# First image's attention maxima moved four units earlier across a group boundary of the qkv stage

## What was changed

A constant `EARLY = 4` shifts the maxima: those of heads 0 to 3 of image 0 now follow units 14 to 17 of the third group, and unit j of the fourth group is followed by maximum j + 4. The turning of the finished maxima and their negation come four units earlier too. The operands of image 0 are loaded in the second group, between its two writes of relative rows, and those of images 1 and 2 one place earlier in the third. The hardware loop over the second and third groups is written out on TensorE and VectorE; ScalarE and GpSimd keep theirs.

```diff
+EARLY = 4
...
+            def load_image(b):
+                load_operands(b, b, 0)
+                load_operands(b, b, 1)
+
             for it in range(B // QB):
                 write_heads(it)
-                if it == B // QB - 2:
-                    load_operands(0, 0, 0)
-                    load_operands(0, 0, 1)
+                if it == 2:
+                    load_image(1)
                 if it == B // QB - 1:
                     sp.wait_ge(z_drained, 1)
                     load_maxima(0, 0)
-                for d in range(2):
-                    write_rel(it, d)
-                    if it == B // QB - 2:
-                        load_operands(1 + d, 1 + d, 0)
-                        load_operands(1 + d, 1 + d, 1)
+                write_rel(it, 0)
+                if it == 1:
+                    sp.wait_ge(qk_out, QK_OUT)
+                    for d in range(2):
+                        sp.wait_ge(rel_out[d], REL_OUT)
+                    load_image(0)
+                if it == 2:
+                    load_image(2)
+                write_rel(it, 1)
...
                         if not following:
-                            first_maximum(j)
+                            first_maximum(j + EARLY)
                         elif not first and j == 1:
...
                     if not following:
-                        first_maximum(j)
-                    elif j in (REL_UNIT + 3, REL_UNIT + 4):
+                        first_maximum(j + EARLY)
+                    elif it == B // QB - 2 and j >= UNITS - EARLY:
+                        first_maximum(j - UNITS + EARLY)
+                    if following and j in (REL_UNIT + 3, REL_UNIT + 4):
                         low_parts(n_hi, it * 2 + 4, 1, in_T[1], n_lo, j == REL_UNIT + 3, j == REL_UNIT + 4)
...
-            with dve.Fori(1, B // QB - 1, 1) as it:
+            for it in range(1, B // QB - 1):
                 inputs(it, True)
...
-                    if j == HEADS + 2 and not following:
+                    if j == HEADS + 2 - EARLY and not following:
                         negate(0, 0)
...
                 if j == 0:
+                    pe.wait_ge(n_lo, CHUNKS - 1)
                     pe.wait_ge(k_const, 16 * 2 * RING)
...
                         if not following:
-                            first_maximum(QK_UNITS * u + QK + g)
+                            first_maximum(QK_UNITS * u + QK + g + EARLY)
+                            if QK_UNITS * u + QK + g == HEADS + 1 - EARLY:
+                                pe.wait_ge(n_lo, CHUNKS + 1)
+                                maxima_rows(0, 0, 0)
...
                     if not following:
-                        first_maximum(j)
-                        if j == HEADS + 1:
-                            pe.wait_ge(n_lo, CHUNKS + 1)
-                            maxima_rows(0, 0, 0)
+                        first_maximum(j + EARLY)
+                    elif it == B // QB - 2 and j >= UNITS - EARLY:
+                        first_maximum(j - UNITS + EARLY)
                     elif j == REL_UNIT + 1:
                         chunk_transposes(it * 2 + 3, 1)
...
-            with pe.Fori(1, B // QB - 1, 1) as it:
+            for it in range(1, B // QB - 1):
                 inputs(it, True)
```

More of the change, by code:

```diff
@@ L1809, in inputs @@
                         if not following:
-                            first_maximum(QK_UNITS * u + m)
+                            first_maximum(QK_UNITS * u + m + EARLY)
                     if first and u == 0:
```

## The program it belongs to

```python
    def _L1_conv_ref(x, qkv_w, qkv_b, proj_w, proj_b, rel_pos_h, rel_pos_w):
        ...
        qkv = x.reshape(b, hw, dim) @ qkv_w + qkv_b
        ...
        rel_h = jnp.einsum('bhwc,hkc->bhwk', r_q, Rh)
        rel_w = jnp.einsum('bhwc,wkc->bhwk', r_q, Rw)
        attn_bias = (rel_h[:, :, :, :, None] + rel_w[:, :, :, None, :]).reshape(b * nH, hw, hw)
        attn = jnp.einsum('bqd,bkd->bqk', q, k) * scale + attn_bias
        attn = jax.nn.softmax(attn, axis=-1)
        out = jnp.einsum('bqk,bkd->bqd', attn, v)
```

## Baseline

| | |
|---|---|
| time, median of 3 runs | 732.42 us (731.65 to 736.4) |
| profiled execution, its own time | 730.8 us |
| its span | 729.0 us |
| TensorE busy | 676.8 us (93%) |
| VectorE busy | 507.6 us (70%) |
| ScalarE busy | 450.0 us (62%) |
| GpSimd busy | 314.8 us (43%) |
| share of the chain that ended last: maxima load (`qa<-negm`) | 4% |
| the same: maxima reductions L1077 | 2% |
| the same: relative-position products L1837 | 2% |

### Profiler output for the unedited kernel

How to read it: one execution, slowest core, us unless ns; L and a number is a source line. 1 busy time by engine, 2 the same in 40 slices (tenths; PEclk the granted TensorE clock), 3 DMA queues, 4 the chain that set the end, 5 groups by cost and what they waited for, 6 DMA issues and landing times.

```text
span 729.0 us, 17428 instructions
## 1 busy us (share of the span) xinstructions
PE 676.8 (93%) x6083; PEld 440.9 (60%) x6083; DVE 507.6 (70%) x1254; ACT 450.0 (62%) x812; POOL 314.8 (43%) x420
## 2 busy tenths in 40 slices
PE   7998686698987999999999999999999999999997
PEld 4877354466676566666666556565555665666654
DVE  5888799988888788888888554555555555556443
ACT  5765799956763767677777754545454544454442
POOL 6528326663776334444331033433334343434332
PEclk9989799999999999999999999999999999999999
DMA  8600000026578444444442000000000000000000
GB/s 236 147 1 1 0 1 0 0 49 204 174 223 249 135 129 126 135 121 112 116 115 56 5 1 1 23 1 23 1 22 0 22 0 22 0 5 16 0 24 22
DMA packets 58250, 45.92 MB, mean 63 GB/s; under 512 B 6415, under 2 KB 50255, under 8 KB 58195
## 3 DMA queue, kind: packets, MB, share of 16 engines
q1 hardware_dynamic: 56380, 40.99, 19.7%
q0 software_dynamic: 1824, 4.33, 2.1%
HBM read 28.40 MB, written 15.73 MB: 61 GB/s over the span
## 4 chain that ended last, share of the span: by engine, by line
PE 62%; DVE 18%; issue 6%; ACT 6%; DMA 4%; POOL 2%; SPq 1%; DVEq 1%; ACTq 0%; POOLq 0%
PE S L1962 12%; PE Z L1994 9%; PE S L1994 7%; PE Z L1877 4%; PE T L1780 4%; DMA qa<-negm 4%; PE S L1753 3%; PE S L1865 3%; DVE mx L1077 2%; PE Z L1753 2%; PE S L1650 2%; PE S L1999 2%; PE S L1837 2%; PE S L1888 1%; POOL turned L718 1%
## 5 line engine op out<-in xcount | busy, mean ns | idle before, releaser
L794 POOL TENSOR_TENSOR hl<-hf,hh 128x512 f16<-128x512 f32 x96 | 111.0, 1157 | 197.7 <-ACT hh L1564 197.7
L1077 DVE TENSOR_REDUCE mx<-T 128x2 f32<-128x512 f32 x192 | 124.9, 688 | 23.7 <-PE T L1780 23.1
L1564 ACT ACTIVATE hh<-hf 128x512 f16<-128x512 f32 x96 | 60.5, 630 | 81.5 <-DVE hf L1280 81.5
L1962 PE MATMUL S<-wdown,hh 128*128 128x192 f16 x744 | 86.9, 246 | 0.0
L1527 ACT ACTIVATE prob<-S 128x512 f32<-128x512 f32 x128 | 72.4, 592 | 22.6 <-PE S L1865 21.3
L1994 PE MATMUL S<-T,wgu 128*128 128x512 f16 x336 | 79.4, 379 | 0.2
L1994 PE MATMUL Z<-T,wgu 128*128 128x512 f16 x336 | 79.6, 379 | 0.0
L1780 PE MATMUL T<-ka,qa 112*128 112x256 f16 x384 | 74.5, 275 | 2.9 <-DVE mx L1077 1.5
L1280 DVE TENSOR_TENSOR hf<-Z,sg 128x512 f32<-128x512 f32 x48 | 33.0, 687 | 53.2 <-ACT sg L1560 52.9
L1962 PEld LDWEIGHTS S<-wdown,hh 128*128 128x128 f16 x744 | 63.1, 98 | 8.4 <-issue 5.9
L1280 DVE TENSOR_TENSOR hf<-S,sg 128x512 f32<-128x512 f32 x48 | 33.1, 690 | 50.2 <-ACT sg L1560 50.2
(11 more groups left out here) (287 smaller groups left out, 1442.6 us busy)
## 6 DMA issues: line engine op xcount, KB each, us to landing
qk_rows<-qk SPq DMA_DIRECT2D x12, 512.0 KB, 5.0
qk_rows<-rel SPq DMA_DIRECT2D x8, 512.0 KB, 3.7
qa<-qk_rows SPq DMA_DIRECT2D x32, 128.0 KB, 2.8
qa<-qk_rows SPq DMA_DIRECT2D x16, 256.0 KB, 3.5
x<-in_x SPq DMA_DIRECT2D x8, 384.0 KB, 5.5
out<-x SPq DMA_DIRECT2D x7, 384.0 KB, 2.6
qk_rows<-rel SPq DMA_DIRECT2D x8, 256.0 KB, 4.5
qa<-qk_rows SPq DMA_DIRECT2D x32, 64.0 KB, 2.7
```

The costliest lines, as they stand in the source:

```text
L794: gp.tensor_tensor(hl[:, e % 2, m, :], hf[:, m, :], hh[:, e % 2, m, :], ALU.subtract).then_inc(h_lo, 1)
L1077: dve.tensor_reduce(mx[:, o, :, h], m_ring[h % 2].rearrange("p (t k) -> p t k", t=2), AX.X, ALU.max).then_inc(m_drained, 1)
L1564: act.activation(hh[:, e % 2, m, :], hf[:, m, :], ACT.Copy).then_inc(h_hi, 1)
L1962: last = pe.matmul(d_bank[half][:, t * C:(t + 1) * C], h[:, e % 2, m, tok], wdown[:, w, e, m, :], start=(k == m == 0), stop=(k == 2 and m ...
```

## A guess before measuring

The prediction took a full VectorE in the fourth group, then the first score's wait for the negated maxima, as bounds. It summed 1.2 + 0.8 + 0.5 + 0.5 = 3.0 us, less 0.4, and expected 729.8 us, between 726 and 733.

## Timing with the edit

Change in run time: -0.52%.

| | before | after |
|---|---|---|
| time, median of 22 runs each | 731.47 us | 727.02 us |
| ratio, 95% interval | | 0.9948 [0.9928, 0.9969] |
| profiled execution, its own time | 730.8 us | 726.79 us |
| its span | 729.0 us | 725.0 us |
| first score starts (span time) | 235.88 us | 232.73 us |

The kernel became 0.5% faster. The difference of the two spans, 4.0 us, is nearly complete at the second image's first score (3.84 us); what follows only carries it along. The timeline of the changed kernel at the handover, to be read beside the earlier trace rows: the last writes of the qk rows, the load of the negated maxima and the first score.

A forecast was written before the change was run, and what follows sets the result against it.

The forecast's parts named there:

- The bounds: VectorE busy for all 7.60 us before the handover; then the first score waits for negated maxima, TensorE idle 3.37 us.
- the load to land in time: At the handover the maxima load, ready about 2 us sooner and not behind ten operand loads, lands by TensorE's last unit.
- Four maxima moved to the end of the third group: VectorE is nearly full there too, so they push the fourth group's start by 4 x 0.6 = 2.4 us.
- What the fourth group's units that lose their maximum give back: Four units become bound by TensorE's 0.74 us each (2.96 us for four), so only about 1.8 us come back.
- TensorE's last unit: At the fourth group's end, claimed to end near 234 us instead of 232.5.
- The first score: At the handover, claimed to start near 234.7 us, giving 1.2 us.
- The clock: Behind the handover, with almost no idle time, the granted clock should stay up instead of 0.51, worth 0.8 us.
- Writing out the hardware loops over the second and third groups: Saves VectorE's address arithmetic, 0.5 us, and may remove TensorE's stop in the first group, counted at 0.5 us.
- TensorE's unexplained stop in the first group: TensorE's 2.08 us without a cause, which unrolling may or may not remove; a quarter was counted, 0.5 us.
- The 0.4 us for later relative-position writes: Deduction of 0.4 us from the summed gain of 3.0 us, for relative-position writes coming later.

## Afterwards

### Why the prediction was right on the time and wrong on the way to it

The main cause is the order of SyncE's queue, which issues all these transfers one behind the other. With nothing changed but that order the kernel took 727.48 us, a ratio of 0.9954 [0.9934, 0.9973], against 0.9948 [0.9928, 0.9969] for the whole change (727.02 us from 731.47). In the kernel before, SyncE issued the last writes of q and k rows at 228.03 us, because ten loads of image 2's operands were in front of them, and 2.1 us behind them the load of the negated maxima, for which the first score of attention waits. The DMA engines were full (busy share 1.01) and 5.73 us passed from the load's issue to the first score. With the new order alone the writes left 7.6 us ahead of the load, the engines were busy for 0.48 of the time, and 3.78 us passed, although the load itself was issued no earlier in the stage (23.05 us behind the start of the last products of the third of the stage's four groups, before 23.18 us). Moving only five of those operand loads behind the maxima load gave 3.27 us, with image 0's operand loads untouched, so the shorter wait does not need them moved. That kernel's time does not decide by itself: 730.65 us against 731.82, a ratio of 0.9975 [0.9949, 1.0001], as the moved loads were then late for another product. With the new order alone TensorE's idle time ahead of the first score was 1.30 us instead of 3.37, and the granted clock behind it 1.00 instead of 0.51; the next image's first score came 9.84 us behind the first and not 10.88.

The Trainium skill, "DMA: Bandwidth & Descriptors", section "Queues, rings and completion order", says that each DMA engine takes the descriptors of one issuing engine's ring in ring order. The times from the load's issue to the score that waited for it agree. With the writes 2.1 us ahead of the load (before, and with only the hardware loops over the second and third groups written out) it was 5.73 and 5.56 us. With 5.1, 6.9 and 7.6 us between them (five loads moved, the whole change with the negation of the maxima put back to its old place, the new order alone) it was 3.27, 3.76 and 3.78 us. No run here tells a wait in the ring from a wait for the shared bandwidth.

Step by step, with times of one profiled execution of each kernel:

- The bounds (a full VectorE in the fourth group, a late maxima load behind ten operand loads) were named rightly. But the prediction took the load to land in time because it is ready about 2 us sooner and because the ten loads are gone, and did not weigh the two: the new order alone was enough. The load was issued 2.82 us sooner.
- Four maxima moved to the end of the third group were to delay the fourth by 2.4 us. It started 1.94 us later (209.77 to 211.71), while the third group's last products had begun 0.40 us sooner: 2.34 us. Right.
- What the fourth group's units that lose their maximum give back was put at 1.8 us. The group took 22.74 us before and 20.75 us after: 1.99 us. Nearly right.
- TensorE's last unit was put near 234 us. It ended at 232.46 us. This is the first mis-sized term: the prediction's own 2.4 - 1.8 leaves 0.6 us, which makes 233.1 us and not 234. The other 0.65 us are the 0.40 us by which everything began sooner and 0.25 us in the two terms.
- The first score was put at 234.7 us, a gain of 1.2 us. It came at 232.73 us, a gain of 3.15 us. This is the step that failed. It followed from the late last unit and from 0.7 us put behind it, for which no reason was given; the profile has 0.26 us. The gain at the handover is nearly the whole idle time of 3.37 us.
- The clock was put at 0.8 us. From the first score to the turning of the second image's maxima it took 242.86 - 235.88 = 6.98 us before and 238.99 - 232.73 = 6.26 us after: 0.72 us, with the clock at 1.00 after. Right in size, though VectorE's waits in that stretch are part of it too.
- Writing out the hardware loops over the second and third groups was put at 0.5 us for address arithmetic and 0.5 us for TensorE's unexplained stop in the first group. Alone it gave a ratio of 1.0016 [0.9996, 1.0036], no gain. In its trace the stop was 1.31 us shorter and the groups behind it 0.32 us faster, so both terms are there, but the first score was 0.98 us later than before: SyncE's queue, which issued without a gap, took 2.84 us longer over the same transfers. The step failed in its path: the time saved was taken to reach the end, though the first score waited for SyncE's queue. What the loops are worth once that queue is relieved was not measured apart.
- The 0.4 us for later relative-position writes did not show: SyncE began the last four of these writes at 231.46 us, before at 231.66.

Too little was counted at the handover (1.2 us for 3.15) and too much for the loops (1.0 us for nothing), and the two errors cancelled in part. The sum stayed below what was measured: 2.6 us predicted, 4.45 us between the medians. That the time fell within the stated range owes something to this and to the range's width: 726 to 733 us holds the unchanged kernel's 731.47 us as well.

The earlier maxima and the written-out loops together bring little on top of the new order: from the start of the third group's last products to the second image's first score the whole change is 0.32 us ahead of the new order alone (36.35 against 36.67), and the two ratios cannot be told apart. The earlier maxima cost VectorE and TensorE time at the group boundary, and earn it back only through the earlier row: with all of the change in place but the negation put back to its old place the kernel took 729.88 us. With all of the change but SyncE's old order TensorE waited 3.73 us for image 0's operands at the boundary, and the kernel took 733.57 us.

### What to carry to other kernels

Read a small load that an engine waits for together with what its queue issued just ahead of it. Here image 0's maxima load took 5.73 us to its reader and image 1's 3.08 us in the same trace. With such a difference, try moving the bulk transfers in front of it, earlier or later, before moving the arithmetic that makes its data. A bulk load is only free to move behind it when the first reader of every batch in it has been looked up; here five loads thought idle for a whole image were needed at the end of the current step and gave 1.60 us back. Time gained ahead of a queue that issues without a gap need not reach what waits behind it: 1.86 us did not here.

### What was not expected of the hardware

- SyncE's issue of the same transfers was not constant. Three writes of qk rows took it 1.80 us in the kernel before and 3.61 us with the loops written out:

```profile
201.45 1.80 SPq L416 DMA_DIRECT2D qk_rows<-qk  x3
```

  The last of an image's ten operand loads, the same kind of transfer each time, took 0.60 to 1.73 us. How busy the DMA engines are does not explain it: the three longest of these (1.61, 1.69 and 1.73 us) stand where the busy share was 0.47, 0.51 and 0.52, and some of 0.60 us where it was 0.71, 0.76 and 0.88. The cause is open.
- With the loops written out TensorE's stop in the first group's last products, for which the profile names no releaser, was shorter: 2.08, 2.19 and 2.28 us in the three kernels with hardware loops, 0.77, 1.11, 1.27 and 1.29 us in the four without. Why is open.
- The granted clock behind an idle time of TensorE did not follow from that time's length. Ahead of the first score 0.80, 1.30 and 2.63 us left it at 1.00, and 3.37 and 5.32 us were followed by 0.51 for 3.4 us and 0.50 for 5.2 us. But 1.60 us ahead of a maximum, with five operand loads moved, was followed by 0.64 for 4.7 us. And of the three stops in the kernels with hardware loops, 2.08 us left it at 1.00, while 2.19 us (SyncE's new order alone) and 2.28 us (five loads moved) were followed by 0.51 for 3.2 us and 0.57 for 4.0 us. The same fifteen products behind the stop, in the kernel before and in the one with the new order alone:

```profile
171.59 3.40 PE L1753 MATMUL S<-T,wqkv 128*128 128x512 f16 x15
```

```profile
172.29 1.07 PE L1844 MATMUL S<-turned,wrel 128*128 128x64 f16 x17 [2.19 <-issue]
173.16 4.52 PE L1760 MATMUL S<-T,wqkv 128*128 128x512 f16 x15
```

  The fifteen products took 4.52 us there, and 5.09 us with five loads moved, instead of 3.40. This is part of why the traces of these two kernels reach the mark at 209.68 and 209.11 us, the start of the third group's last products, and the other five by 206.97 us.
